# Context rows in SBUF at a stride of 272 words in place of 257, in an eight-core four-layer attention and expert kernel

### What is the reference?

```python
x = x + _L0_xattn_ref(_layernorm(x), W_qkv, W_o, ..., ctx_2048, ctx_2048, 54)   # top 54 scores kept, out = att @ ctx
x = x + _L0_ffn_ref(_layernorm(x), ...)
x = x + _L1_xattn_ref(_layernorm(x), ctx_2048, Wq, Wk, Wv)                      # keys, values = ctx @ Wk.T, ctx @ Wv.T
x = x + _L1_ffn_ref(_layernorm(x), ...)
x = x + _L2_xattn_ref(_layernorm(x), ctx_2048, mask)                            # out = softmax(x @ ctx.T) @ ctx
x = x + _L2_ffn_ref(_layernorm(x), ...)
x = x + _L3_xattn_ref(_layernorm(x), ctx_2048, ctx_2048, ...)
x = x + _L3_ffn_ref(_layernorm(x), ...)
```

### What does the change do?

The row length of the tile cn goes from 257 to 272 words, so that block b begins at word 272 b in place of 257 b. All reads and the load go through the same indices, and words 257 to 271 of a block are not used. Tiles that are allocated behind cn lie further on.

```diff
@@ program
         ct = sb("ct", [P, K, T])
-        cn = sb("cn", [P, B, D + 1])
+        cn = sb("cn", [P, B, D + 16])
         rest_w = sb("rest_w", [P, REST_W])
         g3 = sb("g3", [P, 2, P])
```

### Where does the old version spend its time?

One profiled execution on the slowest core, in us unless ns is written; L12 is line 12 of the kernel. 1 busy time (PEld: TensorE's weight loads), 2 busy tenths in 40 slices (PEclk: granted clock), 3 DMA queues, 4 the chain that ended last, 5 costly groups with the idle time before them and its releaser, 6 DMA issues.

```text
span 159.8 us, 2933 instructions; the slowest of 8 cores (155.8 to 159.8 us)
## 1 busy us (share of the span) xinstructions
PE 149.8 (94%) x1065; PEld 119.9 (75%) x1065; DVE 106.2 (66%) x286; ACT 87.0 (54%) x158; POOL 33.4 (21%) x35
## 2 busy tenths in 40 slices
PE   7629999999998998999999999999999999899993
PEld 6524456667886988989967887888889977578992
DVE  1427925787578968755976789797828956654651
ACT  3004345349997966569876193966376712362630
POOL 2600314120109992000000100000000001315910
PEclk9985799999999999999999999999999999999999
DMA  4899999999997700028994029999999753000000
GB/s 80 227 289 336 243 235 361 326 317 314 279 294 251 273 4 0 4 53 285 281 284 185 0 43 322 280 291 304 330 353 354 267 164 124 6 0 0 0 0 33
DMA packets 9715, 31.13 MB, mean 195 GB/s; under 512 B 1499, under 2 KB 3558, under 8 KB 8166
## 3 DMA queue, kind: packets, MB, share of 16 engines
q1 hardware_dynamic: 9558, 30.96, 62.3%
q10 hardware_dynamic: 144, 0.00, 0.0%
HBM read 30.82 MB, written 0.13 MB: 194 GB/s over the span
## 4 chain that ended last, share of the span: by engine, by line
PE 80%; DVE 7%; DMA 6%; issue 2%; ACT 2%; SPq 1%; POOL 0%; DVEq 0%; ACTq 0%
PE ps L701 19%; PE ps L732 16%; PE ps L621 8%; PE ps L572 6%; DMA ct<-ctx_t 6%; PE ps L711 5%; PE ps L584 4%; PE ps L837 3%; PE ps L726 2%; PE ps L820 2%; PE ps L793 2%; PE ps L549 2%; PE ps L556 2%; PE ps L847 1%; PE ps L635 1%
## 5 line engine op out<-in xcount | busy, mean ns | idle before, releaser
L950 ACT ACTIVATE high_ring<-up_ring 128x1024 fp32r<-128x1024 f32 (+3 forms) x30 | 27.7, 974 | 9.5 <-DMA up_ring<-w_in 9.5
L732 PE MATMUL ps<-down_ring,ht 128*128 128x256 f32 (+2 forms) x116 | 27.8, 380 | 0.0
L1349 DVE TENSOR_TENSOR low_ring<-up_ring,high_ring 128x1024 fp32r<-128x1024 f32 (+2 forms) x24 | 26.2, 1127 | 0.0
L701 PE MATMUL ps<-high_ring,xt_h 128*128 128x512 f32 (+3 forms) x60 | 23.9, 399 | 0.0
L502 POOL TENSOR_TENSOR rstd<-var_eps,mhalf 128x1 f32<-128x1 f32 x8 | 4.7, 591 | 90.5 <-DVE var_eps L1202 80.4
L732 PEld LDWEIGHTS ps<-down_ring,ht 128*128 128x128 f32 (+2 forms) x116 | 20.7, 190 | 2.4 <-issue 0.3
L701 PE MATMUL ps<-low_ring,xt_h 128*128 128x512 f32 (+3 forms) x60 | 22.2, 372 | 0.0
L701 PE MATMUL ps<-high_ring,xt_l 128*128 128x512 f32 (+3 forms) x60 | 17.5, 372 | 0.0
L1047 ACT ACTIVATE s_act<-ps,rstd 128x512 f32<-128x512 f32 (+5 forms) x18 | 10.8, 600 | 11.0 <-PE ps L701 8.5
L621 PE MATMUL ps<-kv_w,ct 128*128 128x512 f32 (+1 forms) x32 | 13.9, 575 | 0.0
L520 POOL TENSOR_TENSOR low_ring<-up_ring,high_ring 128x1024 fp32r<-128x1024 f32 (+1 forms) x6 | 12.6, 2135 | 3.7 <-issue 3.7
(11 more groups left out here) (226 smaller groups left out, 251.4 us busy)
## 6 DMA issues: line engine op xcount, KB each, us to landing
up_ring<-w_in SPq DMA_DIRECT2D x11, 1024.0 KB, 9.9
down_ring<-w_in SPq DMA_DIRECT2D x12, 512.0 KB, 10.1
down_ring<-w_in SPq DMA_DIRECT2D x4, 384.0 KB, 8.7
up_ring<-w_in SPq DMA_DIRECT2D x2, 768.0 KB, 14.0
ct<-ctx_t SPq DMA_DIRECT2D x2, 512.0 KB, 8.0
cn<-ctx_n SPq DMA_DIRECT2D x1, 1024.0 KB, 12.4
up_ring<-w_in SPq DMA_DIRECT2D x2, 512.0 KB, 16.0
rest_w<-rest_in SPq DMA_DIRECT2D x1, 1024.0 KB, 19.2
```

The source lines that it names most:

```text
L701: last = pe.matmul(dst, src[:, k, :], half(g, a, a + group.width), start=p == 0, stop=p == len(parts) - 1)
L732: last = pe.matmul(ps[:, Y_BANK, 0:D], ht[0:size, g % 2, a:a + P], down_ring[0:size, slot, c * D:(c + 1) * D], start=first and c == 0, sto ...
L950: return act.activation(dst, src, ACT.Copy)
L1349: last = dve.tensor_tensor(low_halves(g, a, b), weights(g, a, b), highs(g, a, b).bitcast(F32), ALU.subtract)
```

### How long did it take before?

| what | value |
| --- | --- |
| time, median of 3 runs | 160.84 us (160.24 to 161.03) |
| profiled execution, its own time | 161.63 us |
| span of its slowest core (core 2) | 159.8 us |
| spans of the other cores | 155.8 to 159.0 us |
| TensorE busy | 149.8 us (94%) |
| VectorE busy | 106.2 us (66%) |
| ScalarE busy | 87.0 us (54%) |
| GpSimd busy | 33.4 us (21%) |
| mean granted TensorE clock, core 2 | 0.979 |
| DMA, mean over the span | 195 GB/s, 31.13 MB |

### What was expected?

The prediction took the start to be bound by waits from the ct load into TensorE, without cn's load. Its terms, 0 on the path and perhaps 0.1 us from the ct load, took 160.84 to 160.8 us, range 159.9 to 161.8.

### Faster or slower?

Slower: a run takes 1.1% more time than it did.

| comparison | stride 272 | kernel before | ratio, 95% interval |
| --- | --- | --- | --- |
| first | 162.37 us (162.0 to 162.47 undisturbed) | 160.54 us (159.27 to 161.03) | 1.0107 [1.0055, 1.0158] |
| second | 160.09 us, 12 executions | 160.3 us, 23 | 1.0007 [0.9967, 1.0047] |
| third | 159.74 us, 12 executions | 160.65 us, 23 | 0.9912 [0.9869, 0.9955] |

The prediction was for 160.8 us, range 159.9 to 161.8; the first comparison gave 162.37 us, above the range and 1.1% slower.

The account below looks back on a forecast made before the run.

Parts of the forecast that it names:

- No time on the path: First stretch: cn's load is outside the chain of waits from the ct load into TensorE; 0 on the path.
- the sum: Whole kernel: 0 on the path, perhaps 0.1 us from the ct load; 160.84 becomes 160.8 us.
- the slack of 4.3 us to the first product on these rows: First stretch: cn lands at about 16.7 us, its first product starts at 21.0 us, so landing shifts move nothing.
- The load of the rows might become a little cheaper: DMA queue: of about 3.3 us for cn's 1 MB, 0.3 us come free; perhaps 0.1 us from the ct load.
- The tenth: cn load: estimated extra cost of pieces off the 64-byte grid, a tenth more.
- The readers of the rows keep their durations: Instructions reading cn: shapes are kept, so 273, 498 and 1214 ns should stay.
- The way to a slower result: Moved down_ring and up-side tiles: slower loads or reads, up_ring waits grow 10 to 15% of 9.5 us; 162.0 us.
- The chances of no difference and of a slower result: Whole kernel: within 0.5% 0.75, slower by over 0.5% 0.13.

### Why was the prediction wrong?

**The main cause.** The stride does nothing that these runs can measure. The 1.1% of the first comparison lies in its slowest cores, which fell to half TensorE clock in the first 20 us: each of the changed kernel's three executions near 162 us (162.0, 162.26 and 162.47 us) had at least one core with a mean granted clock of 0.979, and these cores had spans of 160.1 us on average, while the cores at full clock in the same executions had 156.6 us, close to the 156.5 us of the later runs. Compared twice more, the same two kernels came out at 160.09 against 160.3 us and at 159.74 against 160.65 us. With spare TensorE work at the start, which took away the half clock and most of the scatter, the two strides took 162.84 (257 words) and 162.92 us (272), 0.05% apart. Why the slow cores all came in one kernel's executions the first time is not shown; the later comparisons give no sign that the stride brings them about (18 of 440 core spans at 0.979 with stride 257, 5 of 192 with 272).

**What makes an execution long.** At the start TensorE waits for the transposed context and the key and value weights. On some of the cores where these land late, it stands idle between 7.4 and 12 us, and the granted clock falls from 1.00 to 0.50 (2.4 to 1.2 GHz) between 10.8 and 12.8 us; the first key and value products then take 6.6 to 8.4 us in place of 5.4 to 5.8. In the trace of the changed kernel the clock fell on a core that waited 2.39 and 1.29 us, and stayed at 1.00 on one that waited 0.92 and 0.17 us. The Trainium skill, "TensorE: Matmul & The Clock Gate", section "What's actually happening", has the clock depend on how busy TensorE has been, half when idle and full when busy. These two cores agree with it, but the waits alone do not tell a core that falls from one that does not: with stride 272 one that waited 0.76 and 0.90 us fell, and one that waited 1.26 us kept 1.00. Nor is half clock all that makes a core late. Of the 3.56 us between the slowest core and a core at full clock in the trace of the changed kernel, 1.58 are the later landing, and the rest is mostly half clock. Over all executions of both strides below 164 us, cores at full clock had spans of 156.5 us on average, cores with a mean clock of 0.989 158.1 us, and those at 0.979 160.0 us. The metric is the slowest of eight, so one core at 0.979 is mostly what makes an execution long: the 23 that had one took 161.1 to 163.0 us, mean 161.9, and the 59 that had none took 160.0 us on average. Three of the 59 took over 161.4 us all the same. That there was such a core was so in 16 of 55 executions with stride 257, and in 4 of 24 of the later ones with 272. Drawn independently at the pooled 20 in 79, three of three have a chance of 1.6%, and 162.0 us or more, which all three reached, came in only 5 of the 79. Chance alone is therefore a poor account of the first comparison, and a condition in it that favours late landings is not ruled out, though the kernel before took 159.27 to 161.03 us in the same comparison. No run separates the two. A cost of 1% in the stride itself, on every core, is ruled out: it would show on the cores at full clock, which differ by 0.06% (156.44 us, 346 spans with stride 257; 156.53 us, 167 spans with 272).

**Point by point.**

- *No time on the path, since the context rows land well before their first use.* Right for the sum: from the end of layer 0's attention to the end of the span it is 133.9 us with stride 272 and 133.8 us with 257 on the slowest cores. But the slack of 4.3 us to the first product on these rows was that of a core at half clock; the first reader, a VectorE sum, came 2.1 us behind the landing. In the trace of the changed kernel, on cores 0, 3 and 4, at full clock, the weight load for the first of these products waited 0.4 us for this load. The products themselves followed those ahead without a gap on core 4 (17.73 us, behind 17.71), and none of the three was the slowest core. So a slack of 4 us does not hold on fast cores.
- *The load of the rows might become a little cheaper, 0.3 us of DMA time and 0.1 us of the time, if pieces that start off a 64-byte grid cost a tenth more.* Not seen: its mean time to landing over the eight cores was 12.26 and 12.12 us with stride 257, 12.56, 12.21 and 12.15 us with 272. The tenth was an estimate that no run here shows.
- *The readers of the rows keep their durations.* Right: 273 ns for the products, 502 for the ScalarE subtraction and 1213 for the VectorE sum, against 273, 498 and 1214.
- *The way to a slower result, tiles behind it moved by 480 bytes and loaded more slowly, with longer waits for up_ring.* It didn't happen: the wait fell from 9.5 to 5.4 us in the very trace of the slower result. The time that this way gave, 162.0 us, came near the measured one for another reason.
- *160.84 us becomes 160.8 us, range 159.9 to 161.8, with a chance of 0.75 for a time within 0.5%.* This is the step that failed. The sum had no term for the first 26 us of the slowest core, which differ from execution to execution: it took the median of before as fixed and put this scatter at next to nothing. The runs show 160.0 us on average without a core at 0.979 and 161.9 us with one, and the changed kernel had one all three times. The prediction took the scatter from three executions (160.24 to 161.03 us). The profiled execution stood beside them at 161.63 us, with one core at 0.979 and three at 0.989, and was a sign that the slowest core differs each time. Over 22 and 23 executions below 164 us the kernel before ran from 158.76 to 162.51 and from 159.08 to 163.01 us. Medians of three and of four, drawn again and again from the 79 later executions of both strides below 164 us, lie within 0.5% of each other only in about 57 of 100 draws; the first is over 0.5% above the second in about 21, and by as much as in the first comparison in about 7. The chances of no difference and of a slower result should have stood nearer to these.

**What stays open.** Whether the stride is worth a tenth of a per cent: executions below 164 us have means of 160.56 us (55, stride 257) and 160.40 us (27, stride 272, the first three with them), and with standard deviations of 1.09 and 1.16 us the difference of 0.16 us is uncertain by 0.27 us (one standard error). Why the first three with stride 272 all had a core at 0.979 is open too. The shift of the later tiles by 480 bytes was not run apart from the stride; the two together make no difference that was measured. What half clock alone costs in the time of the kernel was not isolated. With three spare products ahead of each of the two waits for the transposed context no core fell to it, yet the mean of the executions below 164 us was 160.97 us against 160.82 us: the spare products cost about what they saved. In the one trace of that kernel the slowest core (159.1 us) was slow for another reason, its last store, which took 3.2 us to land in place of 1.7. How often that happens without spare work is not known; it did not in the first traces of the two kernels.

### What carries over to other kernels?

Ahead of believing a change of 1% in a program on eight cores, look at the span and clock of each core in each execution: if cores at full clock have the same span before and after, the difference lies in which cores were slow, and more executions, on another chip too, show whether it stays. The interval of one comparison need not cover such a draw: the same pair of kernels gave [1.0055, 1.0158] from three and four executions, and [0.9869, 0.9955] from a comparison of 12 and 23. A slack read from the slowest core can be made by that core's own delay, so read it on a fast core too.

### What did the runs show of the hardware?

- TensorE stood idle for 1.55 us and, one group of products later, for 1.52 us (kernel before, core 2). The granted clock fell to 0.50 at about 10.9 us, inside the second of these, and stayed there until about 17.6 us although TensorE worked without a break from 12.5 us on.
- The products of the first microseconds take different times from core to core within one execution: five spare products behind the first transposes took 1.28 us on some cores and 2.34 us on others, with 1.00 granted in the records of both. In five traces without added spare work the cores with 2.34 us had work until about 9 us and mostly kept full clock; two of them fell, with the key and value products starting at 12.32 and 12.18 us.
- Spare work takes out the scatter more readily than it gives time: with three spare products at each of two waits the executions below 164 us spread over 1.35 in place of 3.9 us, and their mean was 160.97 against 160.82 us.
- The last store of the result, 128 KB, landed in 1.7 us on nearly all cores, and in 3.2 us on one and 2.6 us on another of one execution, at full TensorE clock. The first of these was the slowest core.
